# Normalisation on ScalarE with all of x on chip, in the first stage of an attention and expert layer

### What is the reference?

```python
x: (4, 1024, 256)                               # 4096 rows, float32
xn = (x - mean(x)) / sqrt(var(x) + 1e-5)        # per row

# attention, 16 heads of 16
q, k, v = xn @ Wq + bq, xn @ Wk + bk, xn @ Wv + bv
q, k = rope(q), rope(k)
att = softmax(q @ k.T / sqrt(256)) @ v @ Wo + bo

# experts: each of 8 takes the 1024 rows with its highest probability
scores = softmax(xn @ Wr)                       # (4096, 8)
G, idx = top_k(scores.T, 1024)
h = gelu(xn[idx] @ W1 + b1)
ffn = scatter_add(idx, G * (h @ W2 + b2))

return x + att + ffn
```

### Which lines change?

All 8 blocks of x get a place on chip (in memory that the stacks of keys and queries use later) and are loaded one after the other at the start; xn has four buffers. The roots are computed in five groups of blocks. ScalarE normalises, with a scale and a shift for each row that VectorE forms. A block's transposes are copied from PSUM in operations of 1024 columns in place of 512, GpSimd's remainder likewise, and the values' bias is added to two tiles at once; for that the values are laid out by batch, tile and head, and a group of heads is copied from them in pieces of 272 bytes. The turn of block n+2 stands right behind the value product of block n. The loops are written out. The logits of all rows are kept, and softmax's shift, exponential and probabilities are computed once for all of them: the shift behind the last block's values, the probabilities behind the first four products of the rotation.

```diff
+        with ExitStack() as rows:
+            x_all = rows.enter_context(nc.sbuf_tensor("x_all", [P, NBLK, BT, D], F32, side="right"))
...
-        self.values = sb("values", [P, GROUPS, QT, HG, DH + 1])
+        self.values = sb("values", [P, B, QT, H, DH + 1])
...
-    def load_values(self, sp, g, par):
-        sp.dma_start(self.vgr[:, par, :, :, :].rearrange("p t h d -> p (t h d)"),
-                     self.values[:, g, :, :, :].rearrange("p o t h d -> p (o t h d)")).then_inc(self.values_in[par], 16)
+    def load_values(self, sp, b, hg, par):
+        sp.dma_start(self.vgr[:, par, :, :, :].rearrange("p t h d -> p t (h d)"),
+                     self.values[:, b, :, hg * HG:(hg + 1) * HG, :].rearrange("p o t h d -> p (o t) (h d)"))\
+            .then_inc(self.values_in[par], 16)
...
-    xin = sb("xin", [P, 2, BT, D])
-    xn = sb("xn", [P, 2, BT, D])
+    XB = 4
+    xn = sb("xn", [P, XB, BT, D])
...
+    GROUPED = {0: (0, 1), 1: (1, 2), 3: (2, 4), 5: (4, 6), 7: (6, 8)}
+    GROUP_OF = [n for n, (lo, hi) in enumerate(GROUPED.values()) for _ in range(lo, hi)]
...
+            for n in range(2, NBLK):
+                load_x(n)
...
+            def store_xn(n):
+                sp.wait_ge(s_xn, n + 1)
+                sp.dma_start(row_blocks[n], xn[:, n % XB, :, :]).then_inc(s_store[n % XB], 16)
...
-            fill(0)
-            pool.wait_ge(s_ones, 1)
...
-                for kc in range(KC):
-                    pool.wait_ge(s_xnt, n * KC + (kc + 2))
-                    pool.tensor_tensor(xntl[:, kc, bass.ds(n * BLK, BLK)], xt[:, k, kc, :],
-                                       xnth[:, kc, bass.ds(n * BLK, BLK)].bitcast(F32), ALU.subtract).then_inc(s_xlow, 1)
...
+            def x_low(n):
+                pool.wait_ge(s_xnt, n + 1)
+                pool.tensor_tensor(xntl[:, :, n * BLK:(n + 1) * BLK], xt[:, n % 2, :, :],
+                                   xnth[:, :, n * BLK:(n + 1) * BLK].bitcast(F32), ALU.subtract).then_inc(s_xlow, 1)
...
+            for n in range(NBLK):
+                x_low(n)
+                if n >= NBLK // 2 and n < NBLK // 2 + HP:
+                    pool.wait_ge(s_xlow, n + 1)
+                    fill(n - NBLK // 2)
+                    pool.wait_ge(s_ones, n - NBLK // 2 + 1)
+                if n >= NBLK - 2:
+                    w_low(n - (NBLK - 2))
...
-            def values(n, i, k):
-
-
-                for t in range(BT):
-                    dve.wait_ge(s_vr, n * BT + (t + 1))
-                    dve.tensor_tensor(stacks.values[:, bass.ds(i * HG, HG), k * BT + t, :, 0:DH],
-                                      ps[:, 4 + t, 0:D].rearrange("p (g h d) -> p g h d", g=HG, d=DH),
-                                      bv[:, :].rearrange("p (g h d) -> p g h d", g=HG, d=DH), ALU.add)
-                dve.tensor_copy(lg[:, k, :, :], ps[:, 4:4 + BT, D:D + E]).then_inc(s_v, 1)
...
+            def scale_and_shift(n):
+                lo, hi = GROUPED[n]
+                turn = GROUP_OF[n]
+                dve.wait_ge(s_std, turn + 1)
+                dve.reciprocal(rstd[:, lo:hi, :], std[:, lo:hi, :]).then_inc(s_rstd, 1)
+                dve.wait_ge(s_rstd, turn + 1)
+                dve.scalar_tensor_tensor(out=shift[:, lo:hi, :], in0=mean_var[:, lo:hi, :, 0], scalar=-1.0,
+                                         in1=rstd[:, lo:hi, :], op0=ALU.mult, op1=ALU.mult).then_inc(s_shift, 1)
...
+            def values(n):
+                b, at = n // 2, n % 2 * BT
+                for half in range(2):
+                    dve.wait_ge(s_vr, n * 2 + (half + 1))
+                    tiles = slice(at + half * 2, at + half * 2 + 2)
+                    banks = slice(4 + half * 2, 6 + half * 2)
+                    dve.tensor_tensor(stacks.values[:, b, tiles, :, 0:DH],
+                                      ps[:, banks, 0:D].rearrange("p t (h d) -> p t h d", d=DH),
+                                      bv[:, :].rearrange("p (h d) -> p h d", d=DH).unsqueeze(1).to_broadcast([P, 2, H, DH]),
+                                      ALU.add).then_inc(s_val, 1)
+                    dve.tensor_copy(logits[:, n * BT + half * 2:n * BT + half * 2 + 2, :], ps[:, banks, D:D + E]).then_inc(s_v, 1)
+
+            def soft_shift():
+                dve.wait_ge(s_v, 2 * NBLK)
+                dve.tensor_reduce(lmax[:, :], logits, AX_X, ALU.max).then_inc(s_soft, 1)
                 dve.wait_ge(s_soft, 1)
-                dve.tensor_tensor(lsh[:, k, :, :], lg[:, k, :, :],
-                                  lmax[:, k, :].unsqueeze(2).to_broadcast([P, BT, E]), ALU.subtract).then_inc(s_sh, 1)
-
-            def probabilities(n, k):
-
-                dve.wait_ge(s_ex, n + 1)
-                dve.tensor_reduce(lsum[:, k, :], lexp[:, k, :, :], AX_X, ALU.add).then_inc(s_soft, 1)
+                dve.tensor_tensor(logits, logits, lmax[:, :].unsqueeze(2).to_broadcast([P, TILES, E]),
+                                  ALU.subtract).then_inc(s_sh, 1)
+
+            def probabilities():
+                dve.wait_ge(s_ex, 1)
+                dve.tensor_reduce(lsum[:, :], logits, AX_X, ALU.add).then_inc(s_soft, 1)
                 dve.wait_ge(s_soft, 2)
-                dve.reciprocal(lrec[:, k, :], lsum[:, k, :]).then_inc(s_soft, 1)
+                dve.reciprocal(lrec[:, :], lsum[:, :]).then_inc(s_soft, 1)
                 dve.wait_ge(s_soft, 3)
-                dve.sem_inc(s_soft, -3)
-                dve.tensor_tensor(keep.tail[:, bass.ds(n * BT, BT), 0:E], lexp[:, k, :, :],
-                                  lrec[:, k, :].unsqueeze(2).to_broadcast([P, BT, E]), ALU.mult).then_inc(s_prob, 1)
-
-            def blocks(i, last):
-                for k in range(2):
-                    n = i * 2 + k
-                    if not (last and k == 1):
-                        normalise(i + k, 1 - k, n + 1)
-                    values(n, i, k)
-                    if not last:
-                        statistics(i + 1, k)
-                    probabilities(n, k)
-
-            statistics(0, 0)
-            normalise(0, 0, 0)
-            statistics(0, 1)
+                dve.tensor_tensor(keep.tail[:, :, 0:E], logits, lrec[:, :].unsqueeze(2).to_broadcast([P, TILES, E]),
+                                  ALU.mult).then_inc(s_prob, 1)
+                dve.wait_ge(s_prob, 1)
+                for half in range(2):
+                    last = dve.tensor_copy(flat[:, half, :, :],
+                                           keep.tail[:, :, 0:E].rearrange("p (c h) e -> p h c e", h=2)[:, half, :, :])
+                last.then_inc(s_flat, 1)
...
+            statistics(0)
+            scale_and_shift(0)
+            statistics(1)
+            scale_and_shift(1)
+            statistics(2)
+            statistics(3)
+            scale_and_shift(3)
...
+            values(0)
+            statistics(4)
+            statistics(5)
+            values(1)
+            scale_and_shift(5)
+            statistics(6)
+            statistics(7)
+            values(2)
+            scale_and_shift(7)
+            for n in range(3, NBLK):
+                values(n)
+            soft_shift()
...
+                    if not before:
+                        probabilities()
...
-                act.copy(xt[:, k, 0, :], ps[:, k * 2, :]).then_inc(s_xt, 1)
...
-                    act.activation(lexp[:, k, :, :], lsh[:, k, :, :], ACT.Exp).then_inc(s_ex, 1)
-                    if not last:
-                        act.wait_ge(s_var, n + 3)
-                        act.activation(std[:, k, :], var_eps[:, k, :], ACT.Sqrt).then_inc(s_std, 1)
...
+            def roots(n):
+                lo, hi = GROUPED[n]
+                act.wait_ge(s_var, GROUP_OF[n] + 1)
+                act.activation(std[:, lo:hi, :], var_eps[:, lo:hi, :], ACT.Sqrt).then_inc(s_std, 1)
+
+            def normalise(n):
+                act.wait_ge(s_shift, GROUP_OF[n] + 1)
+                if n >= XB:
+                    act.wait_ge(s_store[n % XB], 16)
+                    act.wait_ge(s_tr, n - XB + 1)
+                for t in range(BT):
+                    last = act.activation(xn[:, n % XB, t, :], x_of[n][:, t, :], ACT.Identity,
+                                          scale=rstd[:, n, t:t + 1], bias=shift[:, n, t:t + 1])
+                last.then_inc(s_xn, 1)
+
+            def turned(n):
+                k = n % 2
+                act.wait_ge(s_tr, n + 1)
+                if n >= 2:
+                    act.wait_ge(s_vr, 2 * (n - 1))
+                    act.wait_ge(s_xlow, n - 1)
+                act.copy(xt[:, k, :, :], ps[:, k * 2:k * 2 + 2, :]).then_inc(s_xt, 1)
+                act.copy(xnth[:, :, n * BLK:(n + 1) * BLK], ps[:, k * 2:k * 2 + 2, :]).then_inc(s_xnt, 1)
...
+            roots(0)
+            normalise(0)
+            roots(1)
+            normalise(1)
+            turned(0)
+            roots(3)
+            normalise(2)
+            turned(1)
+            normalise(3)
+            roots(5)
+            turned(2)
+            normalise(4)
```

(140 more changed lines are left out.)

107 lines of the change are left out of this document (28 added, 79 removed).

### Where does the old version spend its time?

One profiled execution on the slowest core, in us unless ns is written; L12 is line 12 of the kernel. 1 busy time (PEld: TensorE's weight loads), 2 busy tenths in 40 slices (PEclk: granted clock), 3 DMA queues, 4 the chain that ended last, 5 costly groups with the idle time before them and its releaser, 6 DMA issues. The chain is left out here.

```text
span 1357.7 us, 24722 instructions
## 1 busy us (share of the span) xinstructions
PE 1229.6 (91%) x7334; PEld 721.3 (53%) x7334; DVE 1045.5 (77%) x1366; ACT 762.6 (56%) x1398; POOL 527.3 (39%) x536
## 2 busy tenths in 40 slices
PE   5687489999999999999999999998899999999997
PEld 4564333333333333333333333325698998899887
DVE  6889988888888889888888888803577567557753
ACT  4555307777777878777877787762423223322320
POOL 4232266666676677500000000002534544455353
PEclk9999859999999999999999999967999999999999
DMA  6345741222222222210111011005724433542422
GB/s 188 108 113 203 246 110 52 78 83 67 78 78 74 81 66 75 71 56 24 44 44 55 24 46 42 1 1 176 237 47 115 98 58 106 125 91 56 110 32 32
DMA packets 99475, 115.12 MB, mean 85 GB/s; under 512 B 23505, under 2 KB 71388, under 8 KB 99424
## 3 DMA queue, kind: packets, MB, share of 16 engines
q1 hardware_dynamic: 76336, 92.86, 22.3%
q0 software_dynamic: 23088, 21.66, 8.7%
HBM read 67.00 MB, written 68.44 MB: 100 GB/s over the span
## 5 line engine op out<-in xcount | busy, mean ns | idle before, releaser
L1139 DVE TENSOR_REDUCE mx<-psum 128x1 f32<-128x1024 f32 x512 | 606.4, 1220 | 72.0 <-PE psum L989 70.8
L1119 ACT ACTIVATE pt<-psum 128x512 f32<-128x512 f32 x1024 | 536.0, 602 | 140.8 <-PE psum L976 138.4
L989 PE MATMUL psum<-kst,qst 48*128 48x512 f32 x1024 | 404.3, 476 | 16.0 <-DVE mx L1139 14.3
L976 PE MATMUL psum<-qst,kst 50*128 50x512 f32 x1024 | 387.1, 457 | 33.4 <-ACT pt L1119 18.6
L976 PEld LDWEIGHTS psum<-qst,kst 50*128 50x128 f32 x1024 | 171.0, 188 | 327.9 <-ACT pt L1119 296.4
L947 POOL DMA_INDIRECT slot_rows<-stage,where x256 | 251.2, 981 | 101.5 <-issue 68.9
L1004 PE MATMUL psum<-pt,vgr 128*17 128x512 f32 x2048 | 277.2, 614 | 0.7 <-ACT pt L1119 0.7
L989 PEld LDWEIGHTS psum<-kst,qst 48*128 48x128 f32 x1024 | 170.9, 190 | 49.1 <-DVE mx L1139 36.1
L1321 POOL COPY turn<-heads 128x256 f32 (+1 forms) x32 | 18.2, 579 | 375.3 <-PEq L1402 357.4
L1445 PE MATMUL psum<-w_high,h_high 128*128 128x256 f32 x512 | 145.0, 283 | 0.0
L1445 PE MATMUL psum<-w_high,h_low 128*128 128x256 f32 x512 | 144.2, 282 | 0.0
(11 more groups left out here) (144 smaller groups left out, 1273.9 us busy)
## 6 DMA issues: line engine op xcount, KB each, us to landing
w<-in_W SPq DMA_DIRECT2D x16, 1024.0 KB, 7.4
qst<-q_parts SPq DMA_DIRECT2D x192, 64.0 KB
kst<-k_parts SPq DMA_DIRECT2D x192, 64.0 KB
rows<-slot_rows SPq DMA_DIRECT2D x8, 1060.0 KB, 5.6
q_parts<-parts SPq DMA_DIRECT2D x16, 512.0 KB, 3.0
k_parts<-parts SPq DMA_DIRECT2D x16, 512.0 KB, 2.8
vgr<-values SPq DMA_DIRECT2D x16, 272.0 KB, 2.5
stage<-xrow POOLq DMA_DIRECT2D x32, 132.5 KB, 2.5
```

Source lines behind the costliest of these rows:

```text
L976: pe.matmul(ps[:, TB + BANK[("tile", u * HG + n)], :], kst[rows, par, j % HP, kt // 4, kt % 4 * P:(kt % 4 + 1) * P], qst[rows, par, half, ...
L989: last = pe.matmul(ps[:, SB + 2 * (slot_of(s) % 2) + half, :], qst[rows, par, qt // 4, j % HP, qt % 4 * P:(qt % 4 + 1) * P], kst[rows, par ...
L1119: act.activation(pt[:, u % 2, j, :], ps[:, TB + BANK[("tile", u * HG + n)], :], ACT.Exp, scale=SCALE).then_inc(exp_done, 1)
L1139: dve.tensor_reduce(mx[:, qt // 4, j, qt % 4:qt % 4 + 1], ps[:, SB + 2 * (slot_of(s) % 2):SB + 2 * (slot_of(s) % 2) + 2, :] .rearrange("p ...
```

### How long did it take before?

| what | value |
|---|---|
| time, median of 3 runs | 1351.57 us (1350.98 to 1361.72) |
| time of the profiled execution | 1359.35 us |
| its span | 1357.7 us |
| TensorE busy in the span | 1229.6 us (91%) |
| VectorE busy | 1045.5 us (77%) |
| ScalarE busy | 762.6 us (56%) |
| GpSimd busy | 527.3 us (39%) |

### What was expected?

No engine is full; a round trip between TensorE, VectorE and ScalarE bounds the norm blocks. About 22 us gained, less about 3 us of VectorE idling, makes about -19 us: 1333 us, range 1325 to 1343 us.

### Faster or slower?

Run time went down by 1.2%.

The changed kernel takes 1337.01 us (median of 5 runs, 1331.07 to 1342.23) against 1350.98 us (median of 5, 1349.06 to 1361.72) of the kernel before. The ratio estimated from the single runs is 0.9877 with a 95% interval of 0.9833 to 0.9921 (the two medians alone give 0.990), so it is 0.8 to 1.7% faster. The profiled execution took 1339.19 us and its span is 1337.6 us.

What follows compares the result with a forecast made beforehand.

Steps and rivals of the forecast that it cites:

- the predicted 22 us: Norm blocks: projection could start at 51 to 52 us instead of 76.89; less 3 us allowance, about 22 us gained.
- the amount given back: Behind the blocks: second projection starts some 4 us late and VectorE idles about 3 us.
- a round trip: Norm blocks: turn, value product and VectorE wait on one another, 8.62 us per turn, TensorE's own work 4.92 us.
- That the change breaks this bound: Norm blocks: VectorE needs under 4 us a block, and with turns two blocks ahead TensorE becomes the bound.
- the 3.30 us: Norm blocks before the change: duration of VectorE's normalisation, for which a block's turn waits.
- value products from 14 us: Norm blocks: value products start at about 14 us as before, taking 37 us with six turns at full clock.
- 3 us for clock and ragged starts: Norm blocks: allowance of 3 us added to the projection's start at 51 to 52 us.
- ScalarE's work: Norm blocks: about 3.8 us a block, two copies at 1.12 us and four normalisations at an estimated 0.4 us.
- VectorE idles some 3 us: Second projection: VectorE idles about 3 us as the probabilities' transpose stands behind four rotation products and the softmax.
- The step that TensorE waits for the probabilities: Ahead of the second projection: transpose waits for the whole softmax on VectorE, starting that projection some 4 us late.
- the short pieces cost nothing: Attention: values' copies in 272-byte pieces cost DMA time, but slack covers it; nothing taken off.
- the rival: Attention: short pieces delay row maxima's transfers, 2 us per head group, about 1365 us; slower by over 1%: chance 0.05.

### Why the predicted time was right, and which steps were off

The main cause of the outcome is that a block of 512 rows in the first stage takes 4.44 us in place of 8.62 us: ScalarE normalises, changes no table in between, and TensorE transposes two blocks ahead, so that TensorE's own work and no longer VectorE's sets the pace. By it the projection of q and k starts 22.13 us earlier, at 54.76 us of the span and not at 76.89 us; 7.90 us of that are given back before the attention starts, and 14 us remain in the time (1350.98 to 1337.01 us). The prediction was 1333 us with a range of 1325 to 1343 us, and the time lies in it. The steps were not all right: the gain in the blocks came out at the predicted 22 us with other terms than those it was added up from, which is partly luck, and the amount given back was mis-sized.

**What bounds a block.** The prediction said a round trip: normalise on VectorE, turn, copy, value product. Turn and normalisation were read rightly. Left out was that the root stood in ScalarE's order behind the block's exponential, with two table loads of 1.28 us between. It mattered less than it looks: with the exponential of the kernel before made a copy, and so without table loads, a block took 8.06 us and the projection started 4.20 us earlier, because VectorE was the next bound right behind. Nor did VectorE wait for the value product, as the prediction said: it was nearly full with its own work in order (44.78 of 53 us in the blocks), and its waits for another engine there were 3.1 us for the root and 0.5 us for an exponential.

**That the change breaks this bound.** Right. In 20 to 50 us TensorE is busy 29.13 of 30 us. The prediction gave the look-ahead the leading part, with the work taken off VectorE beside it; the runs show that three parts are needed, and that each undone alone puts a large piece back. With turns only one block ahead the projection starts 7.84 us later; with the table loads back, 12.96 us; with the normalisation back on VectorE, 16.94 us and the whole gain gone (ratio 1.0003). Of those 16.94 us, 8.06 belong to two fills of GpSimd that the new order puts in the same stretch: moved behind, they no longer hold VectorE. A part of the other 8.88 us is the order that VectorE's list was given for that run, so the price of the normalisation alone is not known more closely. The three come to 37.74 us and not to 22.13, since each puts its own bound in the way. The other parts of the change (the softmax done once, copies of 1024 columns, all of x on chip) were not undone one by one.

**Why the normalisation is so dear on VectorE.** Four tiles take 1.38 us with GpSimd idle, 3.30 us beside its remainder in the kernel before, and 10.10 us beside two fills and a remainder; ScalarE's four take 2.1 us. The prediction had the 3.30 us as VectorE's price without asking why it was not 1.38 us. The Trainium skill, in "SBUF — State Buffer", section "Who interferes with whom", says that VectorE and GpSimd share one pair of ports as an exclusive lock, that VectorE's `tensor_scalar` can run in a two-port mode that takes it, and that the one that comes second is blocked for the whole instruction. No row shows the mode, but the blocking agrees: the 10.10 us end 0.46 us behind GpSimd's last operation, and shrink to 1.37 us once the fills are gone.

**Start and pace of the blocks.** The prediction had value products from 14 us, 37 us for all of them, and 3 us for clock and ragged starts, so 54 to 55 us; the trace has 54.76 us. None of the 3 us went to the clock, which was 0.87 in the old blocks and 1.00 from 20 to 50 us. 2 us went to the start: ScalarE's second normalisation held the second turn until 14.23 us, and the value products began at 15.99 us. They and the turns between them took 36.4 us, up to 52.35 us. Then TensorE waited 2.41 us for the projection, a wait that the prediction did not have. GpSimd ended its last remainder at 54.54 us, 1.38 us behind VectorE's last copy, behind the two fills of 3.5 us that the new order puts in the later blocks. In four of the other kernels TensorE waited there only 0.95 or 0.96 us, for VectorE. So the 3 us came close by luck: 2 + 2.4 - 0.6 us of other things stand for them. That the wait goes when the fills move is not shown, as they were moved only with the normalisation on VectorE. ScalarE's work was put at 3.8 us a block and measured 4.1 us, since a tile costs 0.52 us and not 0.4, and a copy 1.0 us and not 1.12.

**What is given back.** This is the term that was mis-sized: 3 us predicted, 7.90 us measured. Predicted was that VectorE idles some 3 us because the probabilities are transposed ahead of the second projection. Measured are 1.54 us up to VectorE's first product, then 1.56 us of softmax on VectorE (62.14 to 63.70 us) and a wait of 4.61 us for the second projection. The step that TensorE waits for the probabilities was right (4.50 us for some 4). The softmax had been counted for TensorE's lateness, but not as work in VectorE's own way, and the clock not at all: from 54 to 70 us the mean granted clock is 0.68, where the same products ran at 1.00 before, and a pair of products takes 1.05 us in place of 0.63 us. The 1.54 us are this alone, 59.49 - 54.76 = 4.73 us from the projection's start to VectorE's first product in place of 80.08 - 76.89 = 3.19 us. It is 3.19 us as well with the turns one block ahead, with the table loads back and in both kernels with the normalisation on VectorE, where TensorE had waited 0.95 or 0.96 us ahead of it and the pairs ran at 0.63 us; it is 4.73 us behind the wait of 2.41 us. The six pairs of the second projection start over 4.42 us in place of 2.41 us, so by my estimate another 2 us of the 4.61 are the clock's. With the transpose moved behind the second projection VectorE got that projection 4.88 us earlier, but only 1.45 us of it reached the attention.

**The values' copies.** Predicted was that the short pieces cost nothing. They land 0.5 us later. The changed kernel with the probabilities transposed later has the same short pieces, and its attention took 711.34 us from the first row maximum to the last, exactly as in the kernel before; in the changed kernel itself it took 714.23 us, with the clock at 0.50 for some 8 us more of it. Right; the rival, 2 us lost in each of 16 head groups by transfers held up behind the short pieces, did not come.

### What carries over to other kernels?

When a stage is a ring of short steps over several engines, find the pace of the ring (one turn to the next) and each engine's own work in it: removing one step gains only down to the next engine's load, here 0.6 us a block for 2.6 us of table loads, while the look-ahead, the lighter VectorE and the missing table loads together gained 4.2 us. When an operation has two durations in one trace (1.38 and 3.30 us), look at what the neighbour engine does before taking either as its price. And batch work out of a loop only with a place for it: here the batched softmax came to stand between two projections, and from VectorE's first product to its first of the second projection 6.15 of the 22.1 us won were given back. Look at the engine that was off the path, too: GpSimd's fills, moved into the last blocks, made it the last to be done, and TensorE started the next stage behind a wait of 2.41 us and at the lower clock.

### What was not expected of the hardware?

VectorE's normalisation, an operation on SBUF data with two scalars from each row, stands still for as long as GpSimd's operations follow one another, fills included (10.10 us for 1.38 us of work), while VectorE's additions from PSUM beside the same work keep their 0.69 us. Other operations on SBUF data are held as well. The softmax's subtraction over 256 columns took 1.18 us beside GpSimd's last remainder in the changed kernel, and 0.42 us with GpSimd idle in the kernel with the normalisation on VectorE. Even a tiny one is held: VectorE's 128x8 addition of epsilon took 1.91 us beside a GpSimd remainder in the changed kernel and 0.17 us without.

```profile
16.13 2.35 POOL L407 TENSOR_TENSOR xn_t_low<-xt,xn_t_high 128x1024 fp32r<-128x1024 f32 x1 [4.26 <-ACT xn_t_high L651]
...
16.59 1.91 DVE L462 TENSOR_SCALAR var_eps<-mean_var 128x8 f32<-128x8 f32 x1
...
30.69 0.17 DVE L462 TENSOR_SCALAR var_eps<-mean_var 128x8 f32<-128x8 f32 x1
```

A switch of ScalarE's table costs the load alone, 1.28 us: in the run with the table loads back, the load starts as the copy before it ends and the activation follows 1.29 us after the load's start. The Trainium skill, "ScalarE: Activation LUTs", section "What ACT_TABLE_LOAD costs", has the same 1283 ns for the load and adds about 1380 ns of drain to every switch; no such gap stands in these rows, and the measurement decides.
